# Four engines' call order and TensorE's zero products rearranged in a one-launch ViT block

**Profiler page.** One profiled execution on the slowest core, in us unless ns is written; L12 is line 12 of the kernel. 1 busy time (PEld: TensorE's weight loads), 2 busy tenths in 40 slices (PEclk: granted clock), 3 DMA queues, 4 the chain that ended last, 5 costly groups with the idle time before them and its releaser, 6 DMA issues.

```text
span 92.0 us, 1819 instructions; the slowest of 8 cores (90.6 to 92.0 us)
## 1 busy us (share of the span) xinstructions
PE 85.0 (92%) x628; PEld 75.5 (82%) x628; DVE 52.0 (57%) x158; ACT 44.2 (48%) x154; POOL 25.9 (28%) x52
## 2 busy tenths in 40 slices
PE   5996799969999999999799999999999999999960
PEld 4884698459998998999698999998776779999940
DVE  0000309798279999995217897868878871710110
ACT  2200004789634399999930426168154117755300
POOL 7400022500700000000005897824541365610000
PEclk9999999999999999999999999999999999999998
DMA  1989999525699998000000000000000000001010
GB/s 27 289 173 266 267 212 258 139 58 57 110 251 272 228 224 261 24 0 0 0 0 0 7 0 0 0 0 0 7 0 4 0 0 7 0 0 37 0 37 25
DMA packets 3926, 7.45 MB, mean 81 GB/s; under 512 B 1023, under 2 KB 2279, under 8 KB 3918
## 3 DMA queue, kind: packets, MB, share of 16 engines
q1 hardware_dynamic: 3614, 7.07, 32.6%
q10 hardware_dynamic: 304, 0.27, 1.1%
HBM read 7.00 MB, written 0.34 MB: 80 GB/s over the span
## 4 chain that ended last, share of the span: by engine, by line
PE 64%; ACT 14%; DMA 9%; DVE 6%; SPq 2%; POOL 1%; issue 1%; DVEq 0%
ACT logits L507 10%; DMA x_t<-in_x_t 9%; PE pair L1253 9%; PE pair L1129 7%; PE pair L1265 6%; PE pair L998 5%; PE pair L958 3%; PE pair L1116 3%; PE pair L1161 2%; PE pair L1168 2%; PE pair L1185 2%; ACT probs_t L513 2%; PE pair L1223 2%; PE pair L1205 2%; PE pair L1051 1%; POOL rstd L352 1%
## 5 line engine op out<-in xcount | busy, mean ns | idle before, releaser
L958 PE MATMUL pair<-warm 128*32 128x128 f32 x58 | 10.5, 336 | 1.0 <-DVE warm L853 1.0
L507 ACT ACTIVATE logits<-logits,neg_rowmax 111x111 f32<-111x111 f32 (+1 forms) x24 | 8.8, 374 | 1.5 <-DVE neg_rowmax L727 1.5
L958 PEld LDWEIGHTS pair<-warm 128*32 128x32 f32 x58 | 7.2, 137 | 2.8 <-DVE warm L853 1.0
L357 POOL TENSOR_TENSOR rstd<-ve,power 111x1 f32<-111x1 f32 (+1 forms) x3 | 2.0, 667 | 25.4 <-DVE ve L748 25.4
L1253 PEld LDWEIGHTS pair<-qk,w_ff 96*128 96x128 f32 x72 | 8.3, 192 | 0.3 <-issue 0.3
L1253 PE MATMUL pair<-qk,w_ff 96*128 96x111 f32 (+1 forms) x72 | 8.6, 276 | 0.0
L1129 PE MATMUL pair<-w_o,ctx_t 96*111 96x192 f32 (+1 forms) x48 | 8.5, 327 | 0.0
L682 DVE BATCH_NORM_STATS2 stats<-pair 111x6 f32<-111x192 f32 (+1 forms) x3 | 1.1, 364 | 12.1 <-PE pair L998 12.0
L1129 PEld LDWEIGHTS pair<-w_o,ctx_t 96*111 96x111 f32 (+1 forms) x48 | 7.3, 165 | 0.4 <-issue 0.2
L998 PE MATMUL pair<-w_tok,x_t 128*111 128x192 f32 (+1 forms) x36 | 6.9, 331 | 0.6 <-DMA x_t<-in_x_t 0.6
L467 ACT COPY h<-pair 111x192 f32<-111x192 f32 (+1 forms) x3 | 1.0, 318 | 12.6 <-DVE n L694 12.2
(11 more groups left out here) (161 smaller groups left out, 212.0 us busy)
## 6 DMA issues: line engine op xcount, KB each, us to landing
w_ff<-in_w_ff SPq DMA_DIRECT2D x2, 576.0 KB, 11.4
w_qk_a<-in_w_qk_a SPq DMA_DIRECT2D x2, 384.0 KB, 10.3
w_back<-in_w_back SPq DMA_DIRECT2D x1, 720.0 KB, 9.7
w_tok<-in_w_tok SPq DMA_DIRECT2D x2, 288.0 KB, 5.0
w_o<-in_w_o SPq DMA_DIRECT2D x1, 576.0 KB, 6.5
ln_rows<-in_ln_rows SPq DMA_DIRECT2D x1, 420.0 KB, 7.9
w_v_a<-in_w_v_a SPq DMA_DIRECT2D x1, 384.0 KB, 10.7
w_qk_b<-in_w_qk_b SPq DMA_DIRECT2D x2, 192.0 KB, 10.0
```

Source lines behind the costliest of these rows:

```text
L507: act.activation(exp1[0:n, u, at], logits[0:n, u, at], ACT.Exp, bias=neg_rowmax[0:n, u, j:j + 1], accum_out=den1[0:n, u, j:j + 1]).then_in ...
L958: pe.matmul(out[0:32, 0:128], warm[:], warm[:].unsqueeze(1).broadcast_to([128, 4, 32]), start=True, stop=True)
```

**Timings so far.**

| what | value |
| --- | --- |
| median time | 93.74 us |
| profiled execution | 94.17 us, span of its slowest core 92.0 us |
| spans of the 8 cores | 90.6 to 92.0 us, granted TensorE clock 0.996 to 1.000 |
| busy: TensorE, its weight loads | 85.0 us (92%), 75.5 us |
| busy: VectorE, ScalarE, GpSimd | 52.0, 44.2, 25.9 us |
| chain that ended last | TensorE 64%, ScalarE 14%, DMA 9%, VectorE 6% |
| zero products (line 958) | 58 records, 10.5 us busy |

**Reference program.**

```python
h = patchify(x) @ W_tok.T + b + pos_embed            # 36 patches, 768 values each, to 192
h = concat(cls_tok, h)                               # 37 tokens for each image
n = layernorm(h)
q, k, v = n @ w_q, n @ w_k, n @ w_v                  # 8 heads of 96
h = h + softmax(q @ k.T * 96**-0.5 + rel_bias) @ v @ w_o
n = layernorm(layernorm(h)) * g1 + b1                # the second block sees layernorm(h)
scores = sigmoid(n @ Wr + br)                        # a router, its 6 lowest tokens of an image
routed = lowest(-scores, 6)                          # take attention, the others the mix
attn_out = attention(n, 12 heads of 16) @ Wo + bo
mix_out = (n + scores * pooled(scores, n)) @ Wm + bm
r = layernorm(h) + where(routed, attn_out, mix_out)  # with h of before
h = h + r + gelu((layernorm(r) * g2 + b2) @ W1 + bf1) @ W2 + bf2
```

**Patch.** Every call of the kernel before is still made once, with the same instructions, waits, buffers and transfers (SyncE's list is unchanged). What differs is the order of calls in the lists of GpSimd, ScalarE, VectorE and TensorE, and where TensorE's `fill` and `keep_warm` calls stand; the number of zero products is the same. The diff, lists cut at unchanged calls:

```diff
--- before.py
+++ after.py
@@ -424,30 +424,30 @@
 ln2(0)
 ...
 ln2(1)
+by_image(0)
+by_image(1)
+ln2(2)
+pool_rows(0)
+by_image(2)
+normed(1)
+add_mix(0)
+pool_rows(1)
+add_mix(1)
+normed(2)
+merge(0)
+pool_rows(2)
 outer_residual(0)
-by_image(0)
-normed(1)
-ln2(2)
+add_mix(2)
+merge(1)
+add_h3(0)
+ln3(0)
 outer_residual(1)
-pool_rows(0)
-by_image(1)
-add_mix(0)
-by_image(2)
-merge(0)
-pool_rows(1)
 outer_residual(2)
-add_mix(1)
-pool_rows(2)
-add_mix(2)
-ln3(0)
-merge(1)
+merge(2)
 ln3(1)
-add_h3(0)
-normed(2)
-merge(2)
-ln3(2)
 add_h3(1)
 add_h3(2)
+ln3(2)
 
 ...
         @block.scalar
@@ -589,30 +589,30 @@
         act.activation(ff_t[:, m, live(g)], ff1_out(g, m), ACT.Gelu, bias=b_ff1[:, m:m + 1]).then_inc(gelu_done, 1)
 ...
 load_small()
-keep_h(0)
 round_w_v()
 round_n1(0)
-round_n1(1)
+keep_h(0)
 keep_h(1)
 copy_rel()
+round_n1(1)
 keep_h(2)
+round_w_qk(0)
 round_n1(2)
-round_w_qk(0)
 copy_v(0, 0)
 ...
 copy_qk(0)
+copy_v(1, 1)
 copy_qk(1)
 copy_qk(2)
-copy_v(1, 1)
 copy_qk(3)
 ...
 copy_qk(5)
+copy_v(2, 0)
 exponent(0, 2)
-copy_v(2, 0)
 copy_pt(0, 0)
 ...
 copy_pt(0, 1)
@@ -620,52 +620,52 @@
 copy_ctx1(0, 0)
 ...
 copy_pt(0, 2)
+copy_ctx1(0, 1)
+copy_pt(1, 0)
+copy_ctx1(0, 2)
+copy_pt(1, 1)
+copy_ctx1(1, 0)
 exponent(1, 2)
-copy_pt(1, 0)
-copy_ctx1(0, 1)
-copy_pt(1, 1)
-copy_ctx1(0, 2)
-copy_ctx1(1, 0)
+copy_ctx1(1, 1)
 copy_pt(1, 2)
-copy_ctx1(1, 1)
-copy_n2(0)
 exp_score(0)
 copy_ctx1(1, 2)
+copy_n2(0)
 exp_score(1)
+copy_k2(0)
 copy_n2(1)
-copy_k2(0)
+copy_v2(0)
+copy_selected(0)
 copy_gathered(0)
-copy_selected(0)
 copy_k2(1)
-copy_v2(0)
 copy_n2(2)
 ...
 copy_k2(2)
-keep_unrouted(0)
+copy_gathered(1)
 exp_2(0)
-copy_gathered(1)
 copy_v2(2)
 copy_selected(2)
+exp_2(1)
 copy_gathered(2)
 copy_p2(0)
-exp_2(1)
+keep_unrouted(0)
 copy_p2(1)
 exp_2(2)
+keep_unrouted(1)
 copy_attn2(0)
-keep_unrouted(1)
 copy_p2(2)
 copy_attn2(1)
+keep_unrouted(2)
+copy_attn2(2)
 copy_n3(0)
-copy_attn2(2)
 copy_n3(1)
-keep_unrouted(2)
-wake()
 gelu(0)
 ...
 gelu(2)
+wake()
 
 ...
         @block.vector
@@ -874,38 +874,38 @@
 
 ...
 token_moments(0)
+ln1(0)
 token_moments(1)
-ln1(0)
+split_w_v_a()
 ln1(1)
 token_moments(2)
-split_w_v_a()
-ln1(2)
 split_n1(0)
 split_w_v_b()
+ln1(2)
 split_n1(1)
 ...
 split_w_qk_b(0)
+split_w_qk_b(1)
 copy_qk(0)
 copy_qk(1)
-split_w_qk_b(1)
 copy_qk(2)
 ...
 softmax_max(0, 1)
+copy_qk(4)
+softmax_norm(0, 0)
+copy_qk(5)
 softmax_max(0, 2)
-copy_qk(4)
-copy_qk(5)
-softmax_norm(0, 0)
 softmax_norm(0, 1)
+negate_br()
 softmax_max(1, 0)
+softmax_max(1, 1)
 softmax_norm(0, 2)
-softmax_max(1, 1)
 softmax_max(1, 2)
 ...
 softmax_norm(1, 1)
-negate_br()
 softmax_norm(1, 2)
 ...
 ln2(0)
@@ -913,32 +913,32 @@
 residual1(1)
 ...
 ln2(1)
+router(1)
 route(0)
-router(1)
+score(1)
 residual1(2)
+route(1)
 ln2(2)
-score(1)
+q2_by_head(0)
+router(2)
 sum_scores(0)
-router(2)
-route(1)
 score(2)
-q2_by_head(0)
 max_2(0)
 ...
 softmax_2(0)
+max_2(1)
 sum_scores(1)
-max_2(1)
 q2_by_head(2)
 softmax_2(1)
+max_2(2)
 own_ctx2(0)
-max_2(2)
 sum_scores(2)
 ...
 residual2(0)
+own_ctx2(2)
 ln3(0)
-own_ctx2(2)
 residual2(1)
 ...
 residual2(2)
@@ -1269,20 +1269,20 @@
 
 ...
 warm_up()
+fill(2)
 tokens(0, 0)
-fill(2)
 tokens(0, 1)
+fill(3)
 tokens(1, 0)
 ...
 turn_n1(0)
+sum_rel()
 turn_n1(1)
-fill(3)
-sum_rel()
-turn_n1(2)
 values(0, 0)
 values(0, 1)
+turn_n1(2)
 values(1, 0)
 ...
 queries_keys(0)
@@ -1292,9 +1292,9 @@
 queries_keys(3)
 ...
 scores(0, 1)
-scores(0, 2)
 queries_keys(4)
 queries_keys(5)
+scores(0, 2)
 values(2, 0)
 ...
 scores(1, 0)
@@ -1303,75 +1303,75 @@
 scores(1, 1)
 ...
 scores(1, 2)
+probs_values(0, 1)
 turn_probs(0, 2)
-probs_values(0, 1)
 project1(0, 0)
 ...
 probs_values(1, 0)
-turn_probs(1, 2)
 probs_values(1, 1)
 ...
 project1(1, 0)
+turn_probs(1, 2)
 project1(1, 1)
+probs_values(1, 2)
 turn_n2(0)
-probs_values(1, 2)
 project1(2, 0)
+keys2(0)
 score_row(0)
 ...
 turn_n2(1)
+values2(0)
 gather(0)
-keys2(0)
+score_row(1)
 keys2(1)
-values2(0)
+queries2(0)
+gather(1)
 turn_n2(2)
-score_row(1)
 values2(1)
-queries2(0)
+scores2(0)
 keys2(2)
-gather(1)
-scores2(0)
 score_row(2)
-mix(0)
 queries2(1)
 ...
 gather(2)
+keep_warm(1)
 scores2(1)
+queries2(2)
 turn_probs2(0)
-queries2(2)
-keep_warm(1)
+keep_warm(2)
+mix(0)
+scores2(2)
 probs_values2(0)
+turn_probs2(1)
+mix(1)
+probs_values2(1)
+project2(0)
 keep_warm(2)
-scores2(2)
+turn_probs2(2)
+scatter(0)
 keep_warm(2)
-turn_probs2(1)
+probs_values2(2)
+project2(1)
 keep_warm(2)
-project2(0)
-probs_values2(1)
-mix(1)
-scatter(0)
-turn_probs2(2)
-project2(1)
 mix(2)
-probs_values2(2)
-keep_warm(2)
 scatter(1)
+project2(2)
 turn_n3(0)
 keep_warm(2)
-project2(2)
+scatter(2)
 ff1(0, 0)
-scatter(2)
 turn_n3(1)
 ...
 ff1(1, 0)
-ff1(1, 1)
 ff2(0, 0)
 turn_n3(2)
+ff1(1, 1)
 ff2(0, 1)
 ff1(2, 0)
+ff2(1, 0)
 ff1(2, 1)
-ff2(1, 0)
 ff2(1, 1)
 ...
```

**Outcome.** The kernel now needs 0.71% less time.

| | before | changed |
| --- | --- | --- |
| median time, 20 runs each | 93.88 us | 93.09 us |
| ratio to before, 95% interval | 1 | 0.9929 (0.9906 to 0.9952) |
| spans of the 8 cores | 90.6 to 92.0 us | 89.8 to 90.8 us |
| busy: TensorE, VectorE, ScalarE, GpSimd | 85.0, 52.0, 44.2, 25.9 us | 85.1, 52.9, 45.1, 25.7 us |
| TensorE's wait for transposed probabilities | 0.6 us | gone |

The change makes the kernel 0.7% faster: 93.88 x (1 - 0.9929) = 0.67 us. The ratios in this document leave out the slow runs, those that a core at a low TensorE clock made over 1.5% longer than the fastest run of the same kernel; the medians include them.

The account below looks back on a forecast made before the run. The prediction took TensorE as the limit from 20 to 89 us, so only its waits could be saved: 0.3 + 0.5 + 0.3 = 1.1 us off 93.74 us gives 92.6 us, with a range of 91.3 to 93.9 us.

Parts of the forecast that it names:

- the front: Token stage to query/key products: values 0.8 us earlier as VectorE's low weights precede the third norm; 0.3 us kept.
- the middle: First attention, second quad: transposed probabilities copied ahead of ScalarE's exponent call, so TensorE's 0.6 us wait goes; 0.5 us saved.
- the routed second attention: Hidden waits, some 0.2 us at one pair of transposes; a handful of such places give back 0.3 us net.
- the likeliest case: Whole kernel: faster by over 1%, chance 0.55; within 1% had 0.36, slower by over 1% had 0.09.
- of the 0.8 us I keep 0.3 us: Front: third norm and ScalarE's rounding of it come later, query/key products wait for both; 0.3 us remains.
- a handful of such places may give back 0.3 us net: Routed attention: transposes took 0.38 us in one place, 0.19 us in another; such waiting removed saves 0.3 us net.
- 0.14 us a record wherever they stand: Routed attention: the 11 zero products, 22 records, keep costing about 0.14 us a record in any place.
- the premise of the prediction: From 20 to 89 us TensorE is the limit, packed almost without gaps; an order saves only its waiting time.
- The way to the other side: Front: third norm behind weight splits delays query/key products over 1 us, exponents start later: 94.5 us; slower by over 1%: 0.09.

**Why the prediction was right in the total and wrong in three of its terms.**

The prediction was 92.6 us, in a range of 91.3 to 93.9 us, as 0.3 us from the front (the token stage up to the query/key products), 0.5 us from the middle (the first attention) and 0.3 us from the routed second attention. The measured time is 93.09 us, the ratio 0.9929: in the range, but 0.67 us off and not 1.1 us. So the likeliest case, faster by over 1%, did not come true; and the range also holds the time of the kernel before (93.88 us), so that lying in it says little.

**The main cause.** The gain is mostly the middle part: ScalarE's last exponent call goes behind the copies that feed TensorE, and TensorE's last transposes of probabilities go behind projections that are ready. With this part alone the kernel before took 93.37 us against 93.82 us, ratio 0.9928, as the whole change has it. The mean span of a core, over all the runs that the ratios use, is finer: it fell by 0.52 us with the middle alone, by 0.13 us with the front's new order alone, and by 0.67 us with the whole change. So of the three terms the middle came out at its 0.5 us, the front at 0.1 us and the routed attention at nothing.

**The middle, foretold as 0.5 us.** The mechanism was right: TensorE's wait of 0.55 us for the copied probabilities is gone. That the size fits as well is in part luck, since two misses offset each other. The stretch from the first scores to the third group's projection shrank by 0.89 us with this part alone. The wait was worth 0.72 us from start to start of TensorE's products, not 0.55 us, and most of the rest came at the transposes of the second block's norm, ahead of which TensorE had idled for 0.10 us. Then 0.27 us came back, 0.22 us of it because TensorE now reached the router's score row before VectorE had the scores. In the whole change the shrinkage was 0.56 us only, 22.01 to 21.45 us. The 0.33 us between lie before the middle part: from the first score product to the first output projection it is 11.53 us in core 1 of the kernel before, 11.52 us with the middle alone, 11.66 us with the front alone and 11.88 us in the changed kernel. So 0.13 us come with the front's lists. The other 0.20 us lie in the new order of the first softmax and its score products; no run had that part alone, so which call costs them is not shown.

The prediction also credited ScalarE's order alone; it did not say that TensorE's order has to follow. With ScalarE's order alone the kernel took 98.78 us against 93.66 us. TensorE then met the last transposes ahead of ready work and stood for 2.8 us.

**The front, foretold as 0.3 us.** The prediction had the value products 0.8 us earlier and let 0.5 us of it be lost behind them. The 0.8 us came: the value product that had waited started 0.82 us earlier in the median core (19.09 to 18.27 us), and a wait of 0.6 us for the third norm, which every core had ahead of the values, was gone. The step that failed is "of the 0.8 us I keep 0.3 us": of the 0.82 us only 0.09 us was left at the first scores. The 0.73 us went in two places. The stop for the low part of the query/key weights shows 0.28 us of idle time but delayed the products by 0.55 us, and the third group's transposes, moved from ahead of the value products to among them, took the other 0.2 us. With the front alone the ratio was 0.9988 (0.9958 to 1.0018).

The prediction also left out the three zero products that the change puts between the first and the second group's tokens. The second group's tokens started 0.85 us later, 11.18 to 12.03 us. With those zero products out of the changed kernel the mean span was 0.3 us shorter and the ratio to before 0.988 (0.9836 to 0.9923). In the old place they stood just ahead of the wait for the third norm, and in the new one ahead of work that was ready in cores whose patches had landed. In cores whose patches land late TensorE would have waited there anyway, and the new place costs little: without the zero products the second group started at most 0.2 us sooner behind the first in such cores, and up to 0.95 us sooner in the others. So the slowest core of one profile, where transfers land late, need not show the cost.

**The routed attention, foretold as 0.3 us.** The step "a handful of such places may give back 0.3 us net" failed: that the same pair of transposes took 0.38 us in one place and 0.19 us in another was no sum to be won. With the old order put back behind the third group's projection, the stretch up to the last product was 37.78 us, and with the new one 37.76 us.

**The zero products, foretold as 0.14 us a record wherever they stand.** This sentence failed too. Without the 22 records the stretch was 1.59 us shorter, 0.07 us a record: about half of their 22 x 0.14 = 3.1 us stood in time that TensorE did not win back without them. New idle time accounts for 0.56 us of this in the core looked at; the rest was not traced. A TensorE row with no gap in it, the premise of the prediction, was partly filled by these products. That is probably also why a new order there moved nothing: without them the chain that ended last runs through VectorE, for 2.77 us in one piece in the core looked at.

**The way to the other side,** the third norm pushing the query/key products over 1 us later, did not come about: what stopped those products was their own weights, for 0.55 us, and the first scores were no later.

**What to carry to other kernels.**

Where in-order engines feed each other, put the call that nobody waits for yet behind the copies that the next engine needs, and move its consumer in that engine's list too: here both lists together gave 0.7%, one alone cost 5%. Read what a stop costs from start to start of the products around it: here 0.55 us idle was 0.72 us, and 0.28 us idle was 0.55 us. Cost zero products and other fillers where they stand: three that stood just ahead of a wait cost some 0.3 us in the front once they stood ahead of work that was ready in part of the cores. A row of TensorE that is busy throughout is no proof that TensorE sets the pace while fillers are in it; take them out once and see which engine the chain runs through. That is a diagnosis and not a remedy: without the fillers of the routed attention two of six runs took over 103 us, with one core's clock far down.

**What the runs showed of the hardware that was not expected.**

- With ScalarE's order changed alone TensorE had nothing to do for 2.8 us, and in six of eight cores its granted clock then fell to 0.50, the 1.2 GHz level, though it was busy without a gap soon after. In one of them, the core of the table with the stretches from 44 us on, it was back at 2.4 GHz only some 6 us after TensorE was busy again. The lower clock cost 1.4 to 2.5 us (25.58 to 26.71 against 24.18 us for the same stretch in the two cores that kept the clock). The Trainium skill, "TensorE: Matmul & The Clock Gate", section "What's actually happening", says that the clock has these two levels only and that idleness brings the lower one. The trace agrees: whole slices show 1.00 or 0.50, and values between only where the level changes. In the profiles of the other kernels, whose waits behind the token products are 0.6 us at most, no core's mean granted clock was below 0.995.
- GpSimd's power of one column takes 0.55 us alone and 1.19 to 1.36 us where VectorE has just begun to split weights. Core 3 of the changed kernel:

```profile
14.10 0.96 DVE L857 TENSOR_TENSOR w_v_lo<-w_v_a,w_v_hi 128x768 fp32r<-128x768 f32 x1
14.16 1.31 POOL L352 TENSOR_TENSOR rstd<-ve,power 111x1 f32<-111x1 f32 x1 [2.61 <-DVE ve L686]
...
15.50 0.41 DVE L693 TENSOR_SCALAR n<-pair,mv,rstd 111x128 f32<-111x128 f32 x1 [0.45 <-POOL rstd L352]
```

  The power ends 15.47 - 15.06 = 0.41 us after the split does, and the second group's norm waits 0.45 us for it. In the kernel before, the third group's power had this in every core, and in the changed kernel it is the second group's, in five of eight. The Trainium skill, "SBUF — State Buffer", section "SBUF: two separate sides", says that a VectorE operation with two SBUF inputs and a GpSimd operation that reads SBUF lock each other out for a whole instruction. The power's times here agree with that where the split starts first. Where the power starts first they do not: in core 7 of the changed kernel the split starts 0.02 us after the power (13.80 and 13.78 us) and takes 0.98 us, against 0.94 to 0.96 us otherwise, and the power takes its 0.55 us. No run was made to separate this from other causes.
- The length from the first scores to the last product agrees in the eight cores of a kernel to within 0.1 us where the clock holds, while the starts differ by 0.75 to 2.2 us with the landing of the transfers. So one profile resolves an effect of 0.1 us in a stretch where twenty timed runs leave an interval of 0.4 us. What happens ahead of the first scores it does not resolve as well.
